# Local transformer: the mask laid into the score banks by ScalarE, values moved from SBUF to SBUF in 2 KB rows, and another order of calls

**Profile.** The page is one execution under the profiler, slowest core; times in us unless marked ns, Lnnn a source line. Parts: engine busy times, 40 slices in busy tenths (PEclk is TensorE's granted clock), DMA queues, the critical chain, the costliest instruction groups (busy, mean ns, idle before and its releaser), DMA issues. The chain is left out here.

```text
span 1464.9 us, 44399 instructions; the slowest of 8 cores (1439.9 to 1464.9 us)
## 1 busy us (share of the span) xinstructions
PE 1266.3 (86%) x18357; PEld 904.3 (62%) x18357; DVE 997.2 (68%) x1456; ACT 826.9 (56%) x1608; POOL 691.2 (47%) x767
## 2 busy tenths in 40 slices
PE   7899999867898999799889998999889886889844
PEld 6433433236777888677777776877678774445422
DVE  3878775057775878788777886888678863465235
ACT  3466666435664667566666665666566663235522
POOL 2324430037664567567656775667566650500011
PEclk9599999569887889899999998999899997689855
DMA  2000000043444345724572547344743440000000
GB/s 58 1 1 1 1 1 1 0 136 95 112 105 101 67 103 119 138 68 109 104 147 68 108 107 144 68 103 105 143 97 88 89 89 1 22 1 1 1 0 8
DMA packets 222216, 99.26 MB, mean 68 GB/s; under 512 B 206480, under 2 KB 208400, under 8 KB 221888
## 3 DMA queue, kind: packets, MB, share of 16 engines
q1 hardware_dynamic: 221392, 95.63, 29.8%
q0 software_dynamic: 192, 0.59, 0.1%
q10 hardware_dynamic: 432, 0.20, 0.1%
HBM read 70.82 MB, written 25.56 MB: 66 GB/s over the span
## 5 line engine op out<-in xcount | busy, mean ns | idle before, releaser
L306 ACT ACTIVATE att_PT<-att_pS 128x512 f32<-128x512 f32 (+3 forms) x384 | 187.1, 542 | 162.1 <-PE att_pS L254 86.9
L339 DVE TENSOR_REDUCE att_neg_wide<-att_pM 128x1 f32<-128x1024 f32 (+3 forms) x192 | 203.5, 1087 | 75.7 <-PE att_pM L195 38.3
L1605 POOL TENSOR_TENSOR lw_cos_p<-lw_cos_p,lt_rn 128x1024 f32<-128x1024 f32 x96 | 180.7, 1903 | 6.9
L1244 PE MATMUL lt_pP<-lw_w_hi,lt_x_hi 128*128 128x512 f32 x288 | 143.8, 499 | 11.9 <-POOL lt_x_lo L1620 8.8
L1689 DVE TENSOR_TENSOR lw_cos_p<-lt_pP,lt_tab 128x512 f32<-128x512 f32 x192 | 131.9, 687 | 24.4 <-ACT lt_sq L1418 22.0
L1581 POOL TENSOR_TENSOR lw_cos_p<-lw_cos_p,lw_sin_p 128x512 f32<-128x512 f32 x96 | 122.3, 1274 | 36.9 <-DVE lw_sin_p L1689 35.9
L1620 POOL TENSOR_TENSOR lt_x_lo<-lt_XA,lt_x_hi 128x128 fp32r<-128x128 f32 x48 | 22.0, 459 | 236.7 <-ACT lt_x_hi L1497 236.7
L1689 DVE TENSOR_TENSOR lw_sin_p<-lt_pP,lt_tab 128x512 f32<-128x512 f32 x192 | 130.8, 681 | 0.0
L1317 PE MATMUL lt_pS<-lw_v_t,lt_ex_t 64*32 64x64 f32 x6144 | 79.7, 236 | 58.8 <-issue 57.7
L1245 PE MATMUL lt_pP<-lw_w_lo,lt_x_hi 128*128 128x512 f32 x288 | 119.2, 414 | 6.0 <-issue 6.0
L1418 ACT ACTIVATE lt_sq<-lt_pP 128x512 f32<-128x512 f32 x192 | 110.0, 602 | 22.6 <-PE lt_pP L1246 17.0
(11 more groups left out here) (306 smaller groups left out, 2755.0 us busy)
## 6 DMA issues: line engine op xcount, KB each, us to landing
lw_v_t<-lt_v SPq DMA_DIRECT2D x384, 128.0 KB
lt_v<-lt_v_sb SPq DMA_DIRECT2D x48, 512.0 KB, 4.2
lw_stage<-l_wqkv SPq DMA_DIRECT2D x30, 256.0 KB, 3.3
lw_w_o<-l_wo SPq DMA_DIRECT2D x6, 512.0 KB, 5.2
lw_w<-l_w SPq DMA_DIRECT2D x6, 341.0 KB, 4.9
lw_w<-l_w SPq DMA_DIRECT2D x6, 192.0 KB, 6.4
lw_cos_p<-l_wqkv SPq DMA_DIRECT2D x4, 256.0 KB, 4.2
lw_rotary<-c_rotary SPq DMA_DIRECT2D x1, 1024.0 KB, 11.9
```

Source lines behind the costliest of these rows:

```text
L306: act.activation(A.PT[:, GRP * (i % 2) + h, c0:CH], A.pS[s % 3][:, c0:CH], ACT.Exp).then_inc(A.exps, 1)
L339: dve.tensor_reduce(heads[:, n % 2, qt, j, STACK:STACK + 1], A.pM[at % 2][:, :, :].rearrange("p k n -> p (k n)")[:, 0:width], AX.X, ALU.ma ...
L1244: pe.matmul(pP[c % 2][:, :], x_hi[m % 2][:, :], w_hi[b][:, cols], start=True, stop=False)
L1605: pool.tensor_tensor(cp, cp, bcast_last(rn[:, side], LD), ALU.mult).then_inc(scaled[side], 1)
```

**Timings so far.**

- median of 3 runs: 1486.02 us (1475.47 to 1532.7)
- the profiled execution: 1466.75 us
- its span on the slowest core (core 2): 1464.9 us
- spans of the 8 cores: 1439.9 to 1464.9 us
- mean granted TensorE clock of core 2: 0.872
- PE busy: 1266.3 us (86%)
- PEld busy: 904.3 us (62%)
- DVE busy: 997.2 us (68%)
- ACT busy: 826.9 us (56%)
- POOL busy: 691.2 us (47%)

**Computes.**

```python
def local_attention(q, k, v):          # b, h, n, d; w = WINDOW = 32
    ...
    bk2, bv2 = (look(bk), look(bv))    # each window behind the one before it
    ...
    mask = (it < jb) | (it > jb + w) | (jb == -1)
    sim = jnp.einsum('bhwie,bhwje->bhwij', bq, bk2) * QK_SCALE
    sim = jnp.where(mask, -jnp.finfo(sim.dtype).max, sim)
    attn = jax.nn.softmax(sim, -1)
    out = jnp.einsum('bhwij,bhwje->bhwie', attn, bv2)
```

**Patch.** Three things change.

1. The mask. Only tile 0 still has the two mask matmuls. For the others ACT has a new call `lay_mask`, which copies the mask (bf16, read once for each of 16 heads) as 128 x 1024 into `pS`, once `scale_mixed` of the tile before has read it. `score` waits for that and adds to it. So that the accumulate flags stand as it needs them, `mix` starts only its first head's matmuls with `start`, and the others without.
2. The values. The columns of the value weights are put in another order on the host, so that a row of `v_sb` holds the 8 heads of one parity as 2 KB in a piece. `v_sb` has two buffers. `move_values` moves them straight into `v_t`, as ten DMAs: for each parity two of 32 rows (the last window of the tile before, and the first of this) and three of 64 rows. `v_dram`, the store and the loads are gone.
3. The lists of calls have another order on PE, ACT, POOL, DVE and SP. ACT's and SP's calls also stand in later passes (`LANDS` is 6), which moves nothing by itself.

```diff
-LANDS = 5
+LANDS = 6
...
-        pool.memset(W.v_t[0][0:WIN, 0:2], 0.0).then_inc(W.zeros_set, 1)
+        pool.memset(W.v_sb[1][:, :, :], 0.0).then_inc(W.zeros_set, 1)
...
-            def load_values(m):
+            def move_values(m):
...
-                r0 = tile(m)[2]
-                sp.wait_ge(v_stored, 16 * (m + 1))
+                sp.wait_ge(v_read, 2 * (m + 1))
                 sp.wait_ge(pv_ready, max(m - 1, 0))
+                now, last = v_sb[m % 2], v_sb[(m + 1) % 2]
                 for c in range(2):
-                    for w in range(NW):
-                        src = v_dram[r0 + w * WIN:r0 + (w + 2) * WIN, :].rearrange("k (h c d) -> k h c d", c=2, d=LD)
-                        sp.dma_start(v_t[m % 2][c * LD:(c + 1) * LD, w], src[:, :, c, :]).then_inc(v_loaded, 16)
-
-            def store_values(m):
...
+                    r0 = c * LD
+                    to = (lambda r, rows, w: v_t[m % 2][r:r + rows, w].rearrange("p h n -> p (h n)"))
+                    sp.dma_start(to(r0, WIN, 0), last[P - WIN:P, c]).then_inc(v_moved, 16)
+                    sp.dma_start(to(r0 + WIN, WIN, 0), now[0:WIN, c]).then_inc(v_moved, 16)
+                    for w in range(1, NW):
+                        sp.dma_start(to(r0, 2 * WIN, w), now[(w - 1) * WIN:(w + 1) * WIN, c]).then_inc(v_moved, 16)
...
             def body(n):
-                load_values(n)
-                store_values(n + 1)
-                load_next(n + 1)
+                load_next(n - 6)
+                move_values(n - 5)
...
                 if m == 0:
                     pe.wait_ge(consts_made, 2)
-                for c in range(2):
-                    pe.matmul(pS[:, c], ident_b[:, :], bcast_mid(mask[:, m % NT, :], HP), start=True, stop=False, skip_group_check=True)
+                    for c in range(2):
+                        pe.matmul(pS[:, c], ident_b[:, :], bcast_mid(mask[:, 0, :], HP), start=True, stop=False, skip_group_check=True)
+                else:
+                    pe.wait_ge(masked, m)
...
-                                           v_t[m % 2][rows, w, h], start=True, stop=True)
+                                           v_t[m % 2][rows, w, h], start=(h == 0), stop=True, skip_group_check=True)
...
-                    act.wait_ge(v_stored, 16 * m)
-                    act.activation(v_sb[:, (c - 4) * CH:(c - 3) * CH], pP[c % 2][:, :], ACT.Copy).then_inc(v_read, 1)
+                    act.wait_ge(v_moved, MOVES * m)
+                    act.activation(v_sb[m % 2][:, c - 4], pP[c % 2][:, :], ACT.Copy).then_inc(v_read, 1)
...
+            def lay_mask(m):
+                if on(m) and m:
+                    act.wait_ge(zn_ready, m)
+                    act.activation(in_banks(pS[:, :, :]).rearrange("p c h n -> p (c h) n"), bcast_mid(mask[:, m % NT, :], LH),
+                                   ACT.Copy).then_inc(masked, 1)
...
-    a["l_wqkv"] = f["L0_ffn_Wqkv"]
+    w = f["L0_ffn_Wqkv"]
+    v = w[:, :, 2 * INNER:].reshape(DEPTH, P, HP, 2, LD).transpose(0, 1, 3, 2, 4).reshape(DEPTH, P, INNER)
+    a["l_wqkv"] = np.concatenate([w[:, :, 0:2 * INNER], v], 2)
```

More of the change, by code:

```diff
@@ L1013, in local_transformer @@
         layer_norm_all(nc, "lt_ln", XR, XA, ident, ones, ones_mean, shifted=True, guest=W)
[L1014 to L1015 removed]
+        local_layers(nc, d, W, XR, XA, XF, ident, ones, ones_mean)
 class LocalWeights:
@@ L1035, in __init__ @@
         W.v_t = [sb(f"v_t{b}", [P, NW, HP, LD]) for b in range(2)]
+        W.v_sb = [sb(f"v_sb{b}", [P, 2, HP * LD]) for b in range(2)]
         W.k_t = sb("k_t", [P, HP, WIN + 2 * P])
@@ L1123, in local_layers @@
         pF = ps("pF", [P, CH])
-        consts_made, consts_set, zero_stored = (sem(n) for n in ("consts_m", "consts_s", "zero_st"))
+        consts_made, consts_set = sem("consts_m"), sem("consts_s")
         first_zero, summed = sem("first_zero"), sem("summed")
@@ L1391, in body @@
                 hidden(pair(n - 5), 2)
+                project(n, 5)
                 score(n - 1)
-                project(n, 5)
+                project(n + 1, 0)
                 turn_mixed(n - 2, 1)
-                project(n + 1, 0)
                 project(n + 1, 1)
+                close_mlp(pair(n - 5))
                 spread(pair(n - 4))
-                close_mlp(pair(n - 5))
                 out_project(n - 2)
-                project(n + 1, 2)
                 turn_weights(n - 1, 0)
                 turn_weights(n - 1, 1)
+                project(n + 1, 2)
+                mean(pair(n - 3))
                 hidden(pair(n - 4), 0)
-                project(n + 1, 3)
-                mean(pair(n - 3))
                 turn_queries(n, 0)
@@ L1408, in body @@
                 mix(n - 1)
+                project(n + 1, 3)
             steps(body)
@@ L1628, in body @@
             def body(n):
+                refine(n - 1)
+                scale(n - 1, 0)
+                scale(n - 1, 1)
                 add_rotated(n, 0)
+                split_low(n + 1)
+                norm_power(pair(n - 4))
                 make_table(n + 1)
-                split_low(n + 1)
-                low_weights(n - 1)
-                norm_power(pair(n - 4))
                 add_rotated(n, 1)
-                refine(n)
-                scale(n, 0)
-                scale(n, 1)
+                low_weights(n)
             steps(body)
@@ L1761, in body @@
             def body(n):
-                rotate(n, 2, 1)
                 scale_mixed(n - 2)
+                rotate(n, 3, 0)
                 gated(pair(n - 5), 1)
-                rotate(n, 3, 0)
+                guard_variance(pair(n - 4))
                 rotate(n, 3, 1)
+                sum_squares(n, 0)
                 sum_squares(n, 1)
                 guard(n)
-                guard_variance(pair(n - 4))
                 gated(pair(n - 5), 2)
```

82 lines of the change are left out of this document (37 added, 45 removed).

**Outcome.** Change in run time: -3.8%.

| | before | after |
|---|---|---|
| median | 1508.84 us (4 runs, 1475.47 to 1532.7) | 1422.18 us (4 runs, 1416.43 to 1427.93) |
| ratio | | 0.9623, 95% interval 0.9563 to 0.9683 |
| the profiled execution | 1466.75 us | 1420.33 us |
| its span on the slowest core | 1464.9 us (core 2) | 1418.5 us (core 4) |
| DVE, ACT busy | 997.2, 826.9 us | 1017.2, 860.1 us |

The ratio compares undisturbed executions only; the median of before contains two disturbed ones. Measured again with the experiments, on another chip, the changed kernel had 0.9592 (0.9546 to 0.9637).

What follows compares the result with a forecast made beforehand. TensorE was taken to bound the local transformer, VectorE close behind. 27 + 25 + 9 - 4 - 3 = 54 us off 1466.75 gave 1412.7, scaled to the runs as 1426 us; own range 1400 to 1455, overall 1385 to 1478.

Steps and rivals of the forecast that it cites:

- Waits ahead of the mixes: TensorE's idle time ahead of whole mixes, from values queued late on SyncE, would go: 25 us gained.
- The clock behind these waits: TensorE's lowered granted clock after late mixes would recover: 9 us gained, bounds 0 and 15.
- The mask matmuls: Two matmuls ahead of the scores go for 47 of 48 tiles, counting fully on TensorE: 27 us gained.
- The mask's cover: ScalarE's 1.1 us copy would finish before the score, margin 0.25 to 0.4 us in shorter tiles: 4 us charged.
- the new order gives back what the mask frees: Rival: score waits 0.7 us for the mask every tile, or VectorE's rotations come equally late; 34 us lost, chance 0.19.
- Stops inside mix and score: TensorE's idle time within the dense matmul groups would stay, issue inside mixes and scores still about 45 us.
- the row at 703.85: Timeline of a matmul group stopping 1.46 us after 80 matmuls, with the DMA engines 7% busy in that stretch.
- Moves issued at 0.34 us: SyncE would issue each value move in 0.34 us, so ten need 3.4 us, or 8.9 at the old rate.
- Both ends fitted: At either issue rate, the moves land 7 to 12 us after v_read, before the mix over 20 us later.
- The slower rival: Stage load behind the moves delays ScalarE: up to 165 us lost, over 2% slower from 2.8 us lateness; chance 0.08.
- The order, 3 us: Rearranged calls leave VectorE little room in each local-transformer tile: 3 us charged, between 0 and the mask's whole gain.

Runs made afterwards that it cites:

- the late mixes put back on purpose: On the value path alone, twelve of the 48 mixes held back until two small chained transfers were through: 0.9936 of the kernel before.
- the value path alone: The kernel before with only the values changed (ten moves, two buffers, host column order), mask matmuls and other engines' call order kept: 0.9479.
- both parts: The kernel before with the moves and the mask on ScalarE, in the old order of calls: 0.9601.
- the kernel that lays the mask twice: On the value path alone, ScalarE's mask copy into the score banks, TensorE's wait for it, and the two mask matmuls all the same: 0.9831.
- the copy aside: On the value path alone, ScalarE also copies the mask into the exponentials' buffer; TensorE doesn't wait and the matmuls lay the mask: 0.9507.

**Why the prediction was right, and where not.**

The forecast was 1426 us, a ratio to the median shown of 0.960; the result is 1422.18, and 0.9623 to the kernel before. That the number holds is luck. In the stage the value path gave 68 us, where the sum had 34 (25 and 9); mask and order together took 10, where the sum had them give 20 (27 less 4 and 3). The two errors, 34 and 30 us, cancel.

- **Waits ahead of the mixes, 25 us: right.** None is left. They went because the moves no longer stand behind the stage load's wait.
- **The clock behind these waits, 9 us with bounds of 0 and 15: mis-sized.** TensorE's busy time fell by 24 us on core 0, 39 on the slowest core and 30 over the eight. By the late mixes put back on purpose, some 10 us of it belong to the 25 us of waits, so for these the 9 us were about right; what I left out is that the clock was low elsewhere too. On core 2 of the kernel before it was 0.78 from 430 to 530 us, with one late mix in that stretch, and 0.95 on core 0 (first and second row). In the changed kernel's profile all but one of the tiles from 361 to 550 us have 1.00. No run shows why; cores of before with nearly the same waits had 0.92 and 0.97 for their clock.

```profile
430.00:530.00 100.00, 94.08 (x1568) 80.00 (x1569) 73.27 (x107) 61.29 (x115) 58.36 (x65) 0.78 0.49 99
430.00:530.00 100.00, 90.93 (x1967) 77.21 (x1969) 78.17 (x114) 62.18 (x120) 63.59 (x70) 0.95 0.42 94
```

- **The mask matmuls, 27 us: mis-sized, and it doesn't count fully.** They freed 16 us of the stage where nothing replaced them. "They are at a place where TensorE is the bound, so they count fully" was the wrong step: behind them stands a group with stops of its own, and it stopped more (19.1 to 24.6 us).
- **The mask's cover, 4 us: the step that failed.** The copy's duration (1043 ns, for 1.1) and the margin were read about right: TensorE waits for it once, 0.7 us. What failed is "the mask costs nothing if this cover holds". The cover held, and the mask still took back more than it freed: the arrangement with the copy in the score banks costs 33 us of the stage, as longer stops inside the scores and as clock, and the scores stop as long in the tiles in which TensorE finds the copy ready. What in the arrangement does it stays open. The rival "the new order gives back what the mask frees" had the right outcome for the mask, by another way: it wanted 0.7 us of waiting on every tile.
- **Stops inside mix and score, unchanged at about 45 us:** 52.4 us after, 26.2 in the mixes, for about 30, and 26.2 in the scores, for 16.3. The sum of the two is near, but the scores' share grew with the mask. Lighter DMA traffic didn't remove them, as the row at 703.85 had it.
- **Moves issued at 0.34 us: wrong**, they take 0.6. I had read the 0.34 from a load that stands alone in its queue; the same load right behind the moves takes 0.58. Both ends fitted for the mixes, but the stage load is 6 us behind v_read for that reason, and ScalarE waits 41.3 us for it. The slower rival's mechanism is there; 22 waits of 1.9 us on the mean stay below the 2.8 us a tile from which it was to decide, and TensorE waits 11 us.
- **The order, 3 us: right in size.** It is nothing that can be measured (0.9592 and 0.9601).

The version that beats both kernels is the value path alone: 0.9479, 15 us or so below the changed kernel.

**What to carry to other kernels.**

Don't price work moved off the busiest engine by whether the other engine is done in time: here the copy was ready in nearly every tile, and the matmuls that had to follow it still stopped 17 us longer. Put the moved work aside first, with nothing depending on it, and then with the dependence; the two prices were 4 and 33 us. And a DMA that nothing delays belongs ahead of one whose trigger waits for another engine, in each queue.

**What I had not expected of the hardware.**

- Stops of 1 to 3 us inside groups of 128 matmuls, about 50 us in all, which no semaphore explains and DMA traffic explains in small part at most, and which go when the group has 64 instructions in bfloat16.
- What a DMA takes SyncE to issue depends on what stands before it. The stage load takes 0.34 us where it stands alone, and in the changed kernel, right behind the moves, 0.58. A move from SBUF to SBUF in 2 KB rows takes 0.54 to 0.63 for the most part, and 0.54 also behind a pause.

```profile
926.76 1.79 SPq L1196 DMA_DIRECT2D lw_v_t<-lw_v_sb  x3
928.59 0.58 SPq L1043 DMA_DIRECT2D lw_stage<-l_wqkv  x1
```

- The same copy of the mask by ScalarE took 1043 ns into PSUM and 1058 into SBUF. The Trainium skill ("ScalarE: Activation LUTs", step-by-step section) has PSUM as the faster of the two; the trace agrees, by 15 ns.
- VectorE's guard of the norms, 295 ns before, takes 678 to 851 ns when it comes to lie beside GpSimd's work. In the old order the copy on ScalarE does that (851 with both parts, 241 with the value path alone); in the new order it is so without the copy too (678, and 689 with it). In the kernel that lays the mask twice (timeline, core 0) it ends just when GpSimd's instruction does, at 714.1 us:

```profile
712.79 1.27 POOL L1618 TENSOR_TENSOR lw_w_lo<-lw_stage,lw_w_hi 128x512 fp32r<-128x512 f32 x1
713.10 1.01 DVE L1678 TENSOR_SCALAR lt_ssh<-lt_ss 128x32 f32<-128x32 f32 x1
```

The Trainium skill ("Trainium Architecture — The Big Picture", what this means for kernel authors) says that VectorE and GpSimd share a port which one locks for itself; these rows agree. It adds some 18 us to VectorE's busy time in the changed kernel (47 times 0.39) and, as the copy aside shows, costs the kernel some 4 us at most.
